# Contracting each quad of heads over its own 32 rows in the scores of a two-layer attention and expert kernel

## The diff under test

The four masked copies of the queries become one unmasked copy, made by one VectorE instruction on 128 x 128 elements in place of 128 x 512. Each scores matmul takes rows 32j to 32j+31 of the queries and of the keys, where it took all 128 rows. The two matmuls of a unit are issued one behind the other; in the third block the two mask matmuls now stand ahead of both. The tensor `gmask`, its load and its host array are gone.

```diff
-        gmask = sb("gmask", [P, QUADS])
...
-        qg = sb("qg", [P, GROUP, QUADS, P])
+        qg = sb("qg", [P, GROUP, P])
...
             def group_heads(b, src, bias, done):
 
-                nc.vector.scalar_tensor_tensor(
-                    out=qg[:, b], in0=src.rearrange("p (o t) -> p o t", o=1).broadcast_to([P, QUADS, P]),
-                    scalar=bias, in1=gmask[:].rearrange("p (j o) -> p j o", o=1).broadcast_to([P, QUADS, P]),
-                    op0=ALU.add, op1=ALU.mult).then_inc(done, 1)
+                nc.vector.tensor_scalar(qg[:, b, :], src, bias, float(DH) ** -0.5, ALU.add, ALU.mult).then_inc(done, 1)
...
                     if which == 1:
                         mm(out, identb[:], mbig[:, b, :].rearrange(
                             "p (o k) -> p o k", o=1).broadcast_to([P, 4, nk]), stop=False)
-                    last = mm(out, qg[:, b, 2 * half + a, :], km[which][:, b, :, 0:nk], start=which == 0)
+                for a in range(2):
+
+                    rows = slice(32 * (2 * half + a), 32 * (2 * half + a) + 32)
+                    last = mm(psS[n % 2][:, a, 0:4 * nk], qg[rows, b, :], km[which][rows, b, :, 0:nk],
+                              start=which == 0)
                 last.then_inc(s_p, 1)
```

More of the change, by code:

```diff
@@ L58 @@
 STEPS = LATER + UNITS + 6
-QUADS = HEADS // 4
 AHEAD = 4
@@ L307, in build @@
         block = ctx.enter_context(nc.Block())
-        LOADS = [(ident, "ident"), (identb, "identb"), (sel, "sel"), (gmask, "gmask"), (rmask, "rmask"), (tri, "tri"),
+        LOADS = [(ident, "ident"), (identb, "identb"), (sel, "sel"), (rmask, "rmask"), (tri, "tri"),
                  (xa_w, "xa_w"), (xa_b, "xa_b"), (bvrep, "bvrep"), (brow, "brow"), (ff_w, "ff_w"),
@@ L1260, in lay_out @@
             sel[p0 + h, h, :] = 1.0
-    gmask, rmask = np.zeros((P, QUADS), np.float32), np.zeros((P, 4), np.float32)
+    rmask = np.zeros((P, 4), np.float32)
     for h in range(HEADS):
-        gmask[h * DH:(h + 1) * DH, h // 4] = float(DH) ** -0.5
         rmask[h * DH:(h + 1) * DH, h % 4] = 1.0
@@ L1271, in lay_out @@
         "x": f["x"], "ctx": f["ctx_1024"], "mask": f["mask_Bx1xSxS2_if1"].reshape(f["x"].shape[0], P, -1),
-        "ident": eye, "identb": eye.astype(bf), "sel": sel.astype(bf), "gmask": gmask, "rmask": rmask, "tri": tri,
+        "ident": eye, "identb": eye.astype(bf), "sel": sel.astype(bf), "rmask": rmask, "tri": tri,
         "xa_w": T(np.stack([f["L0_xattn_Wq"].T, f["L0_xattn_Wk"].T, f["L0_xattn_Wv"], f["L0_xattn_Wo"].T], 1)),
```

## The computation

```python
# second block, per batch; weights are mixed from the top 2 of 4 experts
q = moe_proj(Wq, bq).reshape(B, T, 16, 8)
k = moe_proj(Wk, bk).reshape(B, T, 16, 8)
v = moe_proj(Wv, bv).reshape(B, T, 16, 8)
scores = jnp.einsum('bthd,bshd->bhts', q, k) / np.sqrt(8)
attn = softmax(scores)
out = jnp.einsum('bhts,bshd->bthd', attn, v).reshape(B, T, C) @ Wo + bo
# third block, per batch; keys and values from the context
scores = jnp.einsum('bhqd,bhkd->bhqk', q, k) / sqrt(8)
scores = jnp.where(attn_mask == 0, -60000.0, scores)
out = einsum('bhqk,bhkd->bhqd', softmax(scores), v) @ Wo.T + bo
```

## Where the time went without the edit

| | before |
|---|---|
| time, median of 3 | 2094.95 us (2094.84 to 2101.85) |
| span of the profiled execution | 2090.8 us |
| mean granted TensorE clock | 0.975 of full speed |
| TensorE (PE) busy | 1858.2 us, 89% |
| weight loads (PEld) busy | 1240.6 us, 59% |
| VectorE (DVE) busy | 1440.9 us, 69% |
| ScalarE (ACT) busy | 1266.3 us, 61% |
| GpSimd (POOL) busy | 197.5 us, 9% |

### Profiler output for the unedited kernel

One profiled execution on the slowest core, in us unless ns is written; L12 is line 12 of the kernel. 1 busy time (PEld: TensorE's weight loads), 2 busy tenths in 40 slices (PEclk: granted clock), 3 DMA queues, 4 the chain that ended last, 5 costly groups with the idle time before them and its releaser, 6 DMA issues.

```text
span 2090.8 us, 38537 instructions
## 1 busy us (share of the span) xinstructions
PE 1858.2 (89%) x12997; PEld 1240.6 (59%) x13060; DVE 1440.9 (69%) x3634; ACT 1266.3 (61%) x2944; POOL 197.5 (9%) x382
## 2 busy tenths in 40 slices
PE   3788999899898999989899898999989899898987
PEld 2556566565665656556565665656556565565655
DVE  2577676776767767676776767767677676767764
ACT  1656657566475765657566565665757556565663
POOL 1010010201001010010100101010010100101000
PEclk8899999999999999999999999999999999999999
DMA  3000000000000000000000000000000000000000
GB/s 115 1 1 20 0 0 19 0 19 0 0 19 0 19 0 0 19 0 19 0 19 0 0 19 0 19 0 0 19 0 19 0 19 0 0 19 0 6 1 6
DMA packets 36647, 21.05 MB, mean 10 GB/s; under 512 B 11128, under 2 KB 35856, under 8 KB 36368
## 3 DMA queue, kind: packets, MB, share of 16 engines
q1 hardware_dynamic: 36624, 20.76, 3.6%
HBM read 16.56 MB, written 4.19 MB: 10 GB/s over the span
## 4 chain that ended last, share of the span: by engine, by line
issue 83%; POOL 7%; PE 6%; DVE 2%; ACT 1%; SPq 1%; POOLq 1%; DMA 0%; another core or an unknown queue 0%; DVEq 0%; ACTq 0%
PE psS L939 4%; POOL rstd L387 3%; POOL XB L392 2%; POOL ve L385 1%; SPq L327 0%; PE psT L1095 0%; DMA mo_b<-in_mo_b 0%; POOL ve L375 0%; PE psO L939 0%; PE psT L939 0%; PE psX L939 0%; ACT pr L541 0%; DVE nm L780 0%; DVE wc L923 0%; POOLq L386 0%
## 5 line engine op out<-in xcount | busy, mean ns | idle before, releaser
L939 PE MATMUL psS<-km,qg 128*128 128x480 f32 (+1 forms) x1024 | 492.9, 586 | 23.8 <-ACT pr L544 23.5
L780 DVE TENSOR_REDUCE nm<-psS 128x8 f32<-128x1024 f32 (+1 forms) x256 | 304.1, 1188 | 131.8 <-PE psS L939 130.0
L472 ACT ACTIVATE pt<-psT 128x1024 f32<-128x1024 f32 (+1 forms) x256 | 263.1, 1028 | 165.8 <-PE psT L1095 165.5
L541 ACT ACTIVATE pr<-psS,nm 128x120 f32<-128x120 f32 (+1 forms) x1024 | 289.8, 374 | 103.9 <-DVE nm L785 88.3
L939 PEld LDWEIGHTS psS<-mo_w,hsc 128*128 128x128 f32 x2048 | 265.2, 192 | 83.4 <-issue 69.8
L939 PE MATMUL psS<-XD,mo_w 128*128 128x512 f32 x512 | 281.9, 645 | 11.0 <-ACT hid L443 8.6
L443 ACT ACTIVATE hid<-psS,mo_b 128x512 f32<-128x512 f32 x256 | 174.4, 687 | 182.3 <-PE psS L939 182.0
L939 PEld LDWEIGHTS psS<-km,qg 128*128 128x128 f32 x1024 | 186.9, 192 | 156.3 <-issue 117.3
L1095 PEld LDWEIGHTS psT<-ident,pr 128*120 128x120 f32 (+1 forms) x2048 | 235.2, 140 | 73.3 <-issue 69.9
L939 PE MATMUL psS<-mo_w,hsc 128*128 128x128 f32 x2048 | 272.2, 276 | 3.9
L1095 PE MATMUL psT<-ident,pr 128*120 128x128 f32 (+1 forms) x2048 | 266.7, 273 | 4.2 <-ACT pt L472 4.2
(11 more groups left out here) (174 smaller groups left out, 2351.6 us busy)
## 6 DMA issues: line engine op xcount, KB each, us to landing
X<-in_x SPq DMA_DIRECT2D x16, 256.0 KB, 3.6
out_x<-X SPq DMA_DIRECT2D x16, 256.0 KB, 2.3
ctx_in<-in_ctx SPq DMA_DIRECT2D x16, 240.0 KB, 3.3
msk_in<-in_mask SPq DMA_DIRECT2D x16, 240.0 KB, 3.4
mo_w<-in_mo_w SPq DMA_DIRECT2D x2, 1024.0 KB
ff_w<-in_ff_w SPq DMA_DIRECT2D x1, 768.0 KB
sel<-in_sel SPq DMA_DIRECT2D x1, 512.0 KB
xa_w<-in_xa_w SPq DMA_DIRECT2D x1, 256.0 KB
```

Of the source, the lines that this page charges most:

```text
L472: nc.scalar.activation(pt[n % 2][0:nk], psT[0:nk].rearrange("p a (h t) -> p (a h) t", t=P), ACT.Copy).then_inc(pt_s, 1)
L541: nc.scalar.activation(pr[n % 2][:, 4 + r, 0:nk], psS[n % 2][:, 1, r * nk:(r + 1) * nk], ACT.Exp, bias=nm[:, n // 2, h:h + 1])
L780: nc.vector.tensor_reduce(m.rearrange("p (a h) -> p a h", a=2), src, AX_X, ALU.max, negate=True).then_inc(nm_s, 1)
L939: return nc.tensor.matmul(out, lhsT, rhs, start=start, stop=stop, **kw)
```

## Measured

The edit saved 2.8% of the run time.

The kernel takes 2040.78 us after the change (median of 4 runs, 2032.44 to 2042.25) against 2094.89 us (median of 4, 2090.03 to 2101.85). The ratio is 0.972, with a 95% interval of 0.970 to 0.974: 54 us, or 2.6%, faster.

The account below looks back on a forecast made before the run. It took TensorE to bound the kernel where the change acts; 2.4 us (second block), 4.0 (third) and 1.0 (query copy) made 7.4 a group, 118 over 16, cut to 105 for waits: 1990 us, 8 times in 10 within 1915 to 2070.

Parts of the forecast that it names:

- the mechanism of the gain: Scores: a unit's two matmuls, on separate array rows and writing separate banks, run at once; if not, 16 us off, 2079 us.
- Scores to fall from 1.98 to between 1.0 and 1.5 us: A unit's scores on TensorE: 1.98 us falls to 1.0 to 1.5, as two passes of one fp32 matmul share rows.
- In the second block ScalarE to take over near 3.0 us a step, so 0.3 us a step off, 2.4 us a turn: Second block: ScalarE's 2.67 us, near 3.0 with hand-offs, limits the 3.36 us step; about 0.3 us off, 2.4 for 8 units.
- 0.5 us a unit in the third block, 4.0 us, and 1.0 us for the query copy: Third block: 0.5 us a unit, VectorE and waits filling the rest; query copy 0.751 to about 0.3 us, part hidden.
- The step that failed: Whole kernel: 7.4 us a group, 118 over 16, less some returning as waits on ScalarE and VectorE: 105 us off.
- the strongest way to a slower kernel: Attention: less busy TensorE gets a lower clock, stretching transposes, values and projections; near 2130 us; slower given 0.06.

## Looking back

### Why the prediction was half right, and what the change really does

Predicted were 1990 us, 1915 to 2070; measured 2040.8. The direction, the range and the mechanism of the gain held (two matmuls at once in separate rows); the likeliest time was 51 us too low, as the gain was 54 us and not 105.

**The main cause of the measured outcome.** The loop makes 16 turns, one for each group of four batches. In a turn come the units of the second block (a unit is one batch and half of its heads), those of the third, and `front`, the rest of the turn. Two fp32 matmuls on different 32-row slices, written to different PSUM banks, run at the same time: a unit's scores, two such matmuls, took 1.13 us instead of 1.98, and with both put on the same 32 rows they took 1.98 us again at full clock. That makes TensorE's work in attention shorter. About half of what it gives was then lost to TensorE's own clock: with the shorter scores TensorE idled 1.88 us behind the first two units of a turn (1.29 before), the granted clock fell from 1.00 to 0.50 (1.2 GHz) for 6.8 to 13.7 us in every turn, and the second block's stretch stayed at 27.2 us a turn. With one useless matmul of 1.12 us put in that idle time the clock stayed at 1.00, the stretch fell to 23.5 us and the kernel to 1984.3 us. In the kernel before, the same extra matmul changed nothing (2098.5 us, ratio 1.000). And in the kernel with the 32 rows but the old masked query copies, one turn in 14 kept its clock there without any extra matmul: it took 23.2 us for the stretch, the others 26.1 to 29.3.

**Scores to fall from 1.98 to between 1.0 and 1.5 us.** Right: 1.13 us. The argument, from column groups that overlapped in the trace to row groups, carried over.

**In the second block ScalarE to take over near 3.0 us a step, so 0.3 us a step off, 2.4 us a turn.** Too small at full clock: the step went from 3.36 to 2.65 us, and the stretch lost 3.7 us a turn once the clock was held. Eight steps of 0.71 would be 5.7 us, but the first ones still wait for the first probabilities: the fourth unit's scores start 6.3 us into the turn in the kernel before and 5.4 us with the clock held. ScalarE, busy 9.64 of 10 us there, leaves less between its instructions than the hand-offs that were added to its 2.67 us a step. As the change stands, though, the term was zero.

**0.5 us a unit in the third block, 4.0 us, and 1.0 us for the query copy.** Too large: 5.0 us was expected and 3.2 came (51.9 to 48.7). With the rows alone the stretch was 49.5 us in turns whose clock held, so the rows gave about 2.3 us and the copy about 0.8. With the copy alone it was 51.0 against 51.8 in such turns, 0.8 again.

**The step that failed: of the sum of 7.4 us a turn, 118 in all, a tenth to come back as waits on ScalarE and VectorE, so 105 off.** With the clock held in attention the turn fell from 126.5 to 119.5 us, 7.0 us, close to the sum. That is partly luck: its term for the second block was 1.3 us too small and those for the third block and the copy 1.8 us too large. What came back of it was not a tenth in waits but half in clock. The prediction had named the clock, but only as the strongest way to a slower kernel, and left it out of the sum. The kernel before showed the place where to look: TensorE busy only 1.71 of 3.00 us at the start of each attention, with work in it that the change was about to halve.

**The clock as a book-keeping of the turn.** Where TensorE runs at half clock it does about half of its work (a unit's scores take 2.08 us in place of 1.13), so half of the time at the lower clock is forgone. Taken off the turn, it leaves two sorts of kernel. The turns and the time at the lower clock are means of the 14 whole turns of the profiled execution:

| kernel | time, us | mean clock | turn, us | at the lower clock, us a turn | turn less half of it |
|---|---|---|---|---|---|
| before | 2094.9 | 0.975 | 126.5 | 3.9 | 124.6 |
| query copy alone | 2088.8 | 0.983 | 126.3 | 3.4 | 124.6 |
| both matmuls on the same 32 rows | 2375.8 | 0.860 | 144.0 | 37.5 | 125.2 |
| 32 rows alone | 2087.5 | 0.917 | 126.2 | 19.7 | 116.3 |
| the change (both) | 2040.8 | 0.944 | 123.3 | 13.2 | 116.7 |
| 32 rows alone, extra matmul | 2018.2 | 0.958 | 121.4 | 7.6 | 117.6 |
| the change, extra matmul | 1984.3 | 0.973 | 119.5 | 5.1 | 116.9 |

The kernels whose scores overlap come out between 116.3 and 117.6 us, the others between 124.6 and 125.2, about 8 us a turn apart. Most of the other differences are time at the lower clock. This is an account good to about 1 us a turn and no more: a fall costs nothing where TensorE isn't what the kernel waits for, and a mean clock over the whole execution holds its first 200 us and its last 100 or so too, which are outside the 14 turns. The four executions of the kernel after had means of 0.944, 0.937, 0.936 and 0.944 and took 2042.3, 2032.4, 2041.1 and 2040.5 us, so the lower mean was not the slower run.

The copy alone gave 7 us and the rows alone 8, both together 54: the parts don't add up. Against the whole change the rows alone are 2.9 us a turn slower, 47 us over 16 turns: 2.1 us in the third block, 0.6 in `front` and 0.2 in the second block. Of the 2.1 us, 0.8 is the larger copy itself. The rest goes with falls of the clock in the third block, of which the whole change has none: with the masked copy a second idle time is 1.90 us long, where the whole change has 1.49. That this difference of idle time brings the falls is read from the traces and not shown. No run changed it alone, and in the rows alone with the extra matmul, 7 of 14 turns have the 1.90 us and no fall behind it.

### What to carry to other kernels

fp32 matmuls over 32 contraction rows gained here where two neighbours in the instruction stream used different 32-row slices (1.13 us for both, 1.98 on the same slice); the shorter contraction by itself gave nothing. They also wrote different PSUM banks, which no run varied. When a change makes TensorE's work shorter, look for the places where it already idles, since the idle time there can grow (1.29 to 1.88 us here), and the granted clock may fall for microseconds after it (6.8 to 13.7 us here): put that into the sum, stretch by stretch. Look at single turns too, as a mean of 27.2 us hid turns of 26.4 to 29.6. If the clock falls, a dummy matmul in the idle time is a quick test, and here it was also the cheapest gain, as large as that of the change itself.

### What the runs showed of the hardware that was not expected

The Trainium skill, TensorE: Matmul & The Clock Gate, Part 1, has TensorE fall to the lower clock after idling and rise to the higher one once it has been busy. The traces agree that falls come with idle times, but the length of one idle time didn't tell whether one would come. With 1.88 us (the change, start of attention) the clock fell in all 14 turns, in 5 of them when only 0.5 us of it was over, with 1.55 us at the same place (the 32 rows with the old copies) in 13 of 14, with 1.90 us in the third block (the same with the extra matmul) in 7 of 14, and with 1.49 us there (the change) in none. The kernel before falls to half clock for 3.4 us in `front` behind idle times of 0.73 and 0.88 us:

```profile
916.84 0.30 PE L1176 MATMUL psT<-ident,xn 128*128 128x128 f32 x1 [0.88 <-DVE xn L651]
...
918.00:922.50 4.50, 4.16 (x6) 1.57 (x7) 4.18 (x23) 2.78 (x4) 0.62 (x2) 0.62 0.00 0
```

Nor did being busy by the trace always bring the clock back: with both matmuls of a unit on the same 32 rows TensorE was busy 30.00 of 30 us and was granted 0.50 throughout. In other turns of that same kernel the lower clock lasted 10.2 us, and in the change 6.8 to 13.7 us. What decides how long it lasts is not shown.

Splitting the change had a cost of its own: the 32 rows without the smaller copy were granted 0.917 on average, less than the whole change (0.944), and most of the gain was gone (8 us in place of 54).
